# Graph layer on eight cores: the loads of the input tiles two at a time

## What was changed

Up to tile 3 nothing changes. From block 4 on one `dma_start` loads two consecutive blocks into two neighbouring slots of `raw`: their 256 rows are dealt out two neighbouring rows to a partition, so that a partition reads one run of 6 KB (full), 4 KB (first) or 2 KB (second). Since x and adj rows move together, the sum over nodes is the same. The load waits for both slots, and both tiles wait for the one load. There are 24 loads of tiles in place of 44.

```diff
+    PAIR = 2
...
+        def landed(i):
+
+            first_of_load = i if i < CT else i - i % PAIR
+            return raw_landed[first_of_load % RAW], (i // RAW + 1) * 16
...
-            for i in range(BLOCKS):
+            for t in range(CT):
+                sp.dma_start(raw[:, t, :], full[t]).then_inc(raw_landed[t], 16)
+
+            for i in range(CT, BLOCKS, PAIR):
                 if i == PARAMS_AT:
                     sp.dma_start(par[:], params).then_inc(params_landed, 16)
                 if i == RAW:
 
                     sp.wait_ge(tile_used, 1)
-                elif i > RAW:
-
-                    sp.wait_ge(lo_ready, i - RAW)
+                if i >= RAW:
+
+                    sp.wait_ge(lo_ready, i + PAIR - 1 - RAW)
                 if RAW <= i < RAW + CT:
 
-                    sp.wait_ge(x_own_taken, i - RAW + 1)
-                source = full[i] if i < FULL else first[i - FULL] if i < TILES else second[i - TILES]
-                sp.dma_start(raw[:, i % RAW, block_cols(i)], source).then_inc(raw_landed[i % RAW], 16)
+                    sp.wait_ge(x_own_taken, i + PAIR - RAW)
+                if i < FULL:
+                    source = full[i:i + PAIR]
+                elif i < TILES:
+                    source = first[i - FULL:i - FULL + PAIR]
+                else:
+                    source = second[i - TILES:i - TILES + PAIR]
+                rows = source.rearrange("t q c -> (t q) c").rearrange("(p r) c -> p r c", r=PAIR)
+                sp.dma_start(raw[:, i % RAW:i % RAW + PAIR, block_cols(i)], rows).then_inc(raw_landed[i % RAW], 16)
...
-                act.wait_ge(raw_landed[i % RAW], (i // RAW + 1) * 16)
+                act.wait_ge(*landed(i))
```

## The program it belongs to

```python
def _cxin_conv(x, a, eps, W, b):          # a is adj, 4096 x 4096; x is 4096 x 128
    ax = a @ x
    h = ax + (1.0 + eps[0]) * ax
    for i in range(3):
        h = relu(h @ W[i].T + b[i])
    return h
out1 = _cxin_conv(x,  adj, eps1, W1, b1)
out2 = _cxin_conv(x2, adj, eps2, W2, b2)
x = _layernorm(x + concatenate((out1, out2), axis=1) @ Wm.T + bm)
```

## The kernel as it stood

| | |
|---|---|
| time, median of 3 | 66.93 us (66.5 to 67.09) |
| profiled execution, the slowest core (4) | span 67.2 us |
| spans of cores 0 to 7 | 63.9, 63.2, 63.1, 65.6, 67.2, 63.5, 63.9, 63.7 us |
| mean granted TensorE clock, the same cores | 0.987, 0.995, 1.000, 1.000, 0.975, 0.986, 0.999, 0.990 |
| busy on core 4: TensorE, VectorE, ScalarE | 59.2, 41.4, 42.1 us |
| chain that ended last, core 4 | TensorE 46%, DMA of full tiles 38% |
| loads: full / first / second, issue to landing | 384 / 256 / 128 KB, median 12.0 / 7.7 / 3.3 us |
| moved by DMA | 13.49 MB in 6676 packets |

### Its profile

The page is one execution under the profiler, slowest core; times in us unless marked ns, Lnnn a source line. Parts: engine busy times, 40 slices in busy tenths (PEclk is TensorE's granted clock), DMA queues, the critical chain, the costliest instruction groups (busy, mean ns, idle before and its releaser), DMA issues.

```text
span 67.2 us, 973 instructions; the slowest of 8 cores (63.1 to 67.2 us)
## 1 busy us (share of the span) xinstructions
PE 59.2 (88%) x321; PEld 47.7 (71%) x321; DVE 41.4 (62%) x108; ACT 42.1 (63%) x105; POOL 3.5 (5%) x10
## 2 busy tenths in 40 slices
PE   5979969999999999971999999999999999999500
PEld 2323646556888888841877899999999999989400
DVE  0002566666999657703999999992687642038860
ACT  5302255467995555506999999993458965487650
POOL 1012120000000000070000000000000000000040
PEclk9999999999999999999855999999999999999999
DMA  0698999889999999999999999898200000000004
GB/s 0 199 291 170 282 296 307 230 265 346 342 366 294 296 325 314 278 259 337 383 356 306 319 270 297 226 218 225 75 0 0 0 0 0 0 0 0 0 0 156
DMA packets 6676, 13.49 MB, mean 201 GB/s; under 512 B 752, under 2 KB 2416, under 8 KB 6672
## 3 DMA queue, kind: packets, MB, share of 16 engines
q1 hardware_dynamic: 6624, 13.31, 65.8%
q0 software_dynamic: 48, 0.13, 0.6%
HBM read 13.18 MB, written 0.26 MB: 200 GB/s over the span
## 4 chain that ended last, share of the span: by engine, by line
PE 46%; DMA 38%; SPq 4%; ACT 4%; DVE 3%; issue 1%
DMA raw<-in_full 38%; PE ps_ax L432 24%; PE ps_half L432 13%; SPq L164 4%; PE ps_z L471 2%; ACT hi L202 2%; PE ps_m L482 1%; ACT hi L200 1%; PE ps_z L491 1%; PE ps_z L463 1%; PE ps_z L461 1%; DVE lo L310 1%; PE ps_z L462 1%; PE ps_half L491 1%; DVE y L335 1%
## 5 line engine op out<-in xcount | busy, mean ns | idle before, releaser
L202 ACT ACTIVATE hi<-raw 128x256 fp32r<-128x256 f32 (+1 forms) x43 | 20.8, 499 | 4.2 <-DMA raw<-in_full 4.1
L310 DVE TENSOR_TENSOR lo<-raw,hi 128x256 fp32r<-128x256 f32 (+1 forms) x43 | 22.6, 538 | 1.0
L432 PE MATMUL ps_ax<-hi 128*128 128x512 f32 (+1 forms) x62 | 20.3, 378 | 2.7 <-ACT hi L202 2.4
L200 ACT ACTIVATE hi<-raw 128x256 fp32r<-128x256 f32 x30 | 12.4, 412 | 10.8 <-DMA raw<-in_full 10.6
L432 PE MATMUL ps_ax<-lo,hi 128*128 128x512 f32 (+1 forms) x62 | 19.0, 356 | 0.0
L432 PE MATMUL ps_ax<-hi,lo 128*128 128x512 f32 (+1 forms) x62 | 18.9, 356 | 0.0
L305 DVE TENSOR_TENSOR lo<-raw,hi 128x256 fp32r<-128x256 f32 x31 | 13.0, 420 | 7.6 <-ACT hi L200 7.4
L432 PEld LDWEIGHTS ps_ax<-hi 128*128 128x128 f32 x62 | 11.5, 195 | 7.0 <-ACT hi L202 5.1
L432 PEld LDWEIGHTS ps_ax<-hi,lo 128*128 128x128 f32 x62 | 12.1, 195 | 1.8
L432 PEld LDWEIGHTS ps_ax<-lo,hi 128*128 128x128 f32 x62 | 12.0, 193 | 1.6
L432 PE MATMUL ps_half<-lo,hi 128*128 128x256 f32 x24 | 6.8, 283 | 0.0
(11 more groups left out here) (56 smaller groups left out, 43.4 us busy)
## 6 DMA issues: line engine op xcount, KB each, us to landing
raw<-in_full SPq DMA_DIRECT2D x20, 384.0 KB, 12.0
raw<-in_first SPq DMA_DIRECT2D x12, 256.0 KB, 7.7
raw<-in_second SPq DMA_DIRECT2D x12, 128.0 KB, 3.3
par<-in_params SPq DMA_DIRECT2D x1, 580.0 KB, 13.2
out<-y_out POOLq DMA_DIRECT2D x1, 128.0 KB, 2.1
out<-y_out SPq DMA_DIRECT2D x1, 128.0 KB, 1.7
```

The source lines that it names most:

```text
L200: nc.scalar.activation(hi[:, s, X0:A0], raw[:, r, X0:A0], ACT.Copy).then_inc(x_hi_ready, 1)
L202: nc.scalar.activation(hi[:, s, cols], raw[:, r, cols], ACT.Copy).then_inc(hi_ready, 1)
L310: nc.vector.tensor_tensor(lo[:, s, cols], raw[:, r, cols], hi[:, s, cols].bitcast(F32), ALU.subtract).then_inc(lo_ready, 1)
L432: return nc.tensor.matmul(dst, x_part[:, s, x], adj_part[:, s, cols], start=start, stop=stop, skip_group_check=reopened)
```

## On the chip

The edit cost 1.7% of the run time.

| | before | after |
|---|---|---|
| time, median | 66.91 us (66.5 to 67.09) | 67.72 us (67.58 to 68.13) |
| ratio, 95% interval | | 1.0166 [1.0099, 1.0233] |
| span of the slowest core, profiled execution | 67.2 us (core 4) | 65.9 us (core 5) |
| spans of all cores | 63.1 to 67.2 us | 64.4 to 65.9 us |
| DMA packets | 6676 | 5332 |

The changed kernel is slower by 1.7%, although its profiled span is shorter. The two profiled executions aren't alike. In the four executions of the changed kernel the time lies about 1.8 us over the slowest span (67.69 us beside 65.9 us), and in 13 later executions of the kernel before the slowest core spans 64.3 to 65.4 us. The 67.2 us of core 4, from which the rows ahead of the prediction come, lie above all of them.

What follows compares the result with a forecast made beforehand. It took the landing of tile 16, which starts TensorE's last four full tiles on the slowest core, as the bound. Added waiting gave 66.9 + 0.5 = 67.4 us, up to 68 us; range 65.2 to 69.0 us.

Steps and rivals of the forecast that it cites:

- Tile 16 now lands with tile 17: Full tiles: tile 16 must wait for tile 17's bytes, 1.3 us at most, 0.5 to 1.0 us on the path.
- I expect little from 6 KB: Full-tile loads: bytes, not packets, looked like the limit, so 6 KB runs would raise the rate little.
- The comparison of 3 KB and 2 KB runs in one core: DMA rate: 3 KB runs at 307 GB/s, mostly 2 KB runs at 299 GB/s at full share, so bytes looked limited.
- The prediction's way to a faster kernel: All cores: longer runs raise the rate, tile 16's wait and clock loss go, about 64.0 us; chance 0.30 for over 1% faster.
- the 1.6 us of clock loss: Core 4 after the tile 16 gap: 24 matmuls took 7.35 us, 5.74 us on core 0, as granted clock fell to 0.50.
- the 1.9 us wait of core 4: TensorE on the slowest core waited 1.89 us for tile 16; this wait goes if longer runs raise the rate.
- TensorE's unbroken work from 31.73 us on: Slowest core: TensorE works without a gap to near the end, so its start on the last four full tiles sets the end.
- the runs of the halves for longer ones: Loads: the change was said to make the runs longer, with little expected from it.

## Looking back

### Why the prediction was right or wrong

The main cause of the measured outcome is that the late loads, the halves of the last 12 tiles, come in pairs. With those alone paired the kernel took 67.71 us against 66.46 us, ratio 1.0198; with the full tiles alone paired it took 66.18 us, ratio 0.9975. The prediction said slower, 67.4 us in a range of 65.2 to 69.0 us, and 67.72 us was measured. Its direction and its range held, but by luck: the reason it gave wasn't the reason, and the late loads had no term in its sum.

- **The step that failed: "Tile 16 now lands with tile 17", 0.5 to 1.0 us on the path.** With the full tiles alone paired, this coupling is there and the time is unchanged. Tiles 16 and 17 landed together at 28.73 us (mean of eight cores), where single loads had brought tile 16 at 28.66 us and tile 17 at 29.93 us. The pair landed when its first tile used to. Two things covered the coupling. Since tile 4 lands with tile 5, TensorE begins its unbroken run at 13.5 to 14.0 us in place of 12.4 to 12.9 us, and so needs tile 16 later. And the longer runs came faster: with all the pairs of the change but in two short runs to a partition, tiles 16 and 17 landed at 29.43 us, 0.8 us behind the single tile 16, and TensorE waited 0.5 to 1.0 us for a full tile on three cores. With long runs, in the changed kernel and with the full tiles alone paired, it waited on none, where before it had waited 0.3 to 1.9 us on four. So the size given to the coupling fits short runs; on the path of this change it was nothing. Full tiles alone in pairs of short runs weren't tried.
- **"I expect little from 6 KB" was too low.** Between 22 and 34 us the cores moved 316 GB/s on average before and 335 GB/s with the full tiles alone paired, and tile 19 landed at 30.89 us, not 32.10 us. In the changed kernel they moved 326 GB/s, with the same pairs in short runs 315 GB/s. The comparison of 3 KB and 2 KB runs in one core, 307 and 299 GB/s, didn't show this. The gain reaches no end time beyond the noise: it helps to offset the coupling. The prediction's way to a faster kernel (longer runs raise the rate, the wait for tile 16 goes, 64.0 us) had this mechanism right and its price wrong: it added the 1.6 us of clock loss and the 1.9 us wait of core 4, whose span of 67.2 us wasn't typical. In 13 later executions the slowest core spanned 64.3 to 65.4 us.
- **What it left out: the late loads.** It took TensorE's unbroken work from 31.73 us on for a proof that nothing after it matters. That held on core 4. But on core 3 of the same execution, the second slowest with 65.6 us, TensorE already waited for a first half:

```profile
42.99 0.39 PE L432 MATMUL ps_half<-hi 128*128 128x256 f32 x1 [0.62 <-DVE lo L310]
```

And VectorE, which with ScalarE splits each half only a little ahead of TensorE, was busy all through 34 to 38 us before the change, ScalarE for at least 3.6 of these 4 us. The change had little reserve for a later landing. The prediction also took the runs of the halves for longer ones; they are the same 2 KB and 1 KB packets as before, 1536 of 2048 bytes and 1664 of 1024 bytes, since they go into separate slots. So it had no faster packets to set against the waits here.

- **How the late pairs cost.** The first block of a pair is issued only when the slot (one of ten places in `raw`) of the second is free, and both are usable only when both have landed. With single loads and the first of these waits alone the kernel took 66.89 us (ratio 1.0041, not clear of noise), with the second alone 67.59 us (ratio 1.0115 [1.0007, 1.0224]), with both 67.43 us (ratio 1.0128 [1.0042, 1.0213]). So the two waits together are shown to cost, 0.96 us of the 1.25 us by the medians, and the shared landing seems to be most of it, but the intervals overlap each other and that of the late pairs, so the shares aren't settled. The rest, if there is one, may lie in the transfer: issued at 36.2 us, a pair of halves landed at 42.11 us, two single ones, issued at 36.12 and 36.50 us, at 40.75 and 41.38 us. Its cause stays open. That the late landing holds up TensorE is seen directly: in the changed kernel ScalarE waited 1.88 us on core 5, the slowest, until 43.42 us, and TensorE 1.22 us behind it. With the first halves alone paired the kernel took 67.63 us (ratio 1.0166), so they carry most or all of the loss.
- **The loss feeds itself.** The slots are freed when VectorE has made the `lo` of a block, so a late landing makes the next issues late. Blocks 40 and 41, second halves near the end, were issued at 42.54 and 43.21 us before and together at 43.83 us after the change (mean of eight cores), and the last two landed at 46.87 and 47.96 us before and at 49.53 us after. Between 46 and 50 us the cores moved 39 GB/s before and 107 GB/s after, and 9 GB/s with the full tiles alone paired. Idle DMA engines ahead of this don't show the loss by themselves: between 38 and 42 us the mean DMA share fell from 0.96 to 0.88, but it was 0.89 with the full tiles alone paired too, where the time is unchanged.

The Trainium skill, page "DMA: Bandwidth & Descriptors", section "Bandwidth", has the rule "Batch DMAs to ≥1 MiB for ≥75% of peak", from loads issued by GpSimd on one core. The loads here are issued by SyncE on eight cores and grow from 384 to 768 KB at most, so the rule isn't tested at its size. In its direction the trace doesn't agree: between 22 and 34 us pairs of the same 3 KB runs moved 315 GB/s and single loads 316 GB/s. What raised the rate was the longer run, 326 GB/s; the measurement decides.

### What to carry to other kernels

Merging two loads couples two things, the free slots that it waits for and the landing of all of its bytes. So weigh it stage by stage: here the full tiles, whose packets grew to 6 KB and which were issued into ten slots with a full queue, were merged without loss or gain, and the late halves, which are taken about as they land, cost 2%. And look whether the run is longer on both sides: here the destination of the halves has a gap, and their packets stayed as they were. Before a sum is built on the slowest core of one profile, see whether its span fits the time of the other executions.

### What was not expected of the hardware

- A load's 16 completions spread widely, and the last decides. In the changed kernel on core 5 those of blocks 30 and 31 came from 40.5 to 43.4 us, fifteen of them by 42.4 us, and ScalarE could start only behind the sixteenth. The Trainium skill, page "DMA: Bandwidth & Descriptors", section "Why a DMA increments its semaphore by 16 and not by 1", says that up to 16 engines finish independently and that only the full 16 mean that all has landed; the trace agrees.
- With the late halves alone in pairs, the loads of blocks 28 to 31 took 5.7 and 5.9 us (issued at 33.85 and 36.18 us, landed at 39.58 and 42.11 us, mean of eight cores), though the DMA share was only 0.86 between 38 and 42 us. The second of them landed 0.7 us behind two single loads of the same bytes issued at 36.12 and 36.50 us. Whether the transfer of a pair is slower by itself, and why, stays open.
- On core 5 a 6144-byte packet of the changed kernel took a median of 234 ns, and a 3072-byte one 121 ns in both kernels: 26.3 against 25.4 bytes to a ns. The gain of the long run is 3% by this, and so it is in the mean GB/s between 22 and 34 us of the changed kernel beside the same pairs in short runs (326 to 315). With the full tiles alone paired it was 6% (335 to 316); why more, wasn't tried.
